# Routed blocks in three parts, layer norm of narrow rows in the block, layer-norm statistics aggregated by GpSimd

## Chip, cores and metric

The kernel runs on one core of a Trainium2 chip. The metric is device time in microseconds, from the first to the last instruction and what lies around it; lower is better. Before the change the median of three runs is 584.21 us (584.05 to 585.17).

## What is computed

`x` is 128 batches of 64 tokens of 128 numbers, 8192 tokens in all. The reference adds two branches to it:

```
x = x + xattn(layernorm(x), ctx, ctx, mask, ...)      # 16 heads of 8, causal and key mask, position table on q and k
x = x + ffn(layernorm(x), wg1, bg1, wg2, w_in, w_out)

layernorm(x) = (x - mean(x)) / sqrt(var(x) + 1e-5)
ffn:  g = gelu(xt @ wg1 + bg1);  probs = softmax(g @ wg2)       # 8 experts
      gates = probs of the two largest, 0 elsewhere
      h = gelu(einsum('nd,edh->enh', xt, w_in))                 # hidden 256
      y = einsum('ne,end->nd', gates, einsum('enh,ehd->end', h, w_out))
```

## The kernel before

**Attention.** The tokens are 64 tiles of 128 (two batches each), in 16 stages of four tiles. Each engine's program is written out by hand as a loop over stages and, within, over the four tiles `u`; semaphores order the engines. Per tile, TensorE makes scores and mask into PSUM, VectorE takes row maxima and subtracts them, ScalarE takes exponentials, TensorE transposes the probabilities, ScalarE copies them out, TensorE multiplies with the values, and VectorE divides (`normalise`: a reciprocal and a product). TensorE projects, and VectorE adds the residual into `rows` (`residual`). VectorE's queue within a stage: at `u` 0 it also adds positions, makes the mask and takes `bn_stats` of the stage two ahead (`ln1_stats`, L806); at `u` 1 it handles the token positions of an older stage, aggregates those statistics (`ln1_variance`, four `bn_aggr`, L811), and takes the statistics of the stage behind (`ln2_stats`, L857); at `u` 2 it takes gate logits and aggregates the second statistics (`ln2_variance`, L862). GpSimd turns mean and variance into a scale and a shift (`rstd_1`, L1185 to L1190, and `rstd_2`, L1218 to L1223: add, multiply, power, multiply on four numbers a partition), ScalarE applies them (`ln1_norm`, L671; `ln2_norm`, L678).

**Routing.** The two chosen experts of a token make one of 28 bins. Every bin has a region in the scratch tensor `routed_rows`, and each token is one row there: its normalised 128 numbers, the residual `x1` (128), eight gates and the token number, 265 numbers in all (`RW`). GpSimd scatters the rows with one indirect DMA per tile (L1248) as soon as the positions in the bins are counted.

**Blocks.** The rows are worked off in 91 blocks of 128, each of one bin: SyncE loads a block (`load_group`, L342), TensorE transposes it (L560), VectorE copies that out of PSUM (`xbT_evac`, L1118), TensorE does the up projections with the block's two experts (eight matmuls, L569), ScalarE applies gelu, TensorE does the down projections (eight matmuls, L580), VectorE weights and adds them (`gated`, L1140 and L1144), and GpSimd scatters the rows to `out` (L1285). The loads go round a ring of ten buffers, so that of block b waits until block b-10 is done. TensorE's order is up(b+1), transpose(b+2), down(b); VectorE's is the gates of b, copy of b+2, `gated(b)`, and then what `behind_gated` hangs there.

Which bin a block belongs to stands in tables that VectorE makes in a chain of small steps (`blocks_of_bins`, `ends_of_bins`, `bins_of_blocks`), TensorE turns (`turn_table`, L493), and VectorE writes (`write_tables`, L971 to L974). There are two parts. The first 24 blocks are full ones that the first 13 stages fill. The other 67 come from all stages; their tables are made behind blocks 6 to 10. The last block of a bin is not full: SyncE stores a block of padding rows behind each bin's end (`pad_regions`, L322, 28 stores, in four quarters ahead of the load groups at blocks 16, 20 and 24), and the first load of the second part waits for all of these.

Of the kernel before, what the change touches and what calls it, by code (L numbers as in the profile page):

```python
# [16 lines left out]
P = 128  # L17
# [5 lines left out]
N = B * L  # L23
# [32 lines left out]
GROUPS = [(p, b, min(GB, PART_OF[p] + NBS[p] - b)) for p in range(2) for b in range(PART_OF[p], PART_OF[p] + NBS[p], GB)]  # L56
PADS_BEFORE = (4, 5, 6, 6)
# [14 lines left out]
def build(nc, x, ctxT, mask, wqT, bq, wkT, bk, wvT, bv, woT, bo, wg1, bg1, wg2, w_in, w_out, out):  # L72
# [39 lines left out]
    with ExitStack() as ctx:  # L112
# [3 lines left out]
        def sem(name):  # L116
# [30 lines left out]
        stat1, mv1, rstd1 = sb("stat1", [P, U, 6]), sb("mv1", [P, U, 2]), sb("rstd1", [P, U])  # L147
        xn = sb("xn", [P, U, D])
        minus_half, eps_s = sb("minus_half", [P, U]), sb("eps_s", [P, U])
        minus_one = sb("minus_one", [P, U])  # L150
        var1, shift1 = sb("var1", [P, U]), sb("shift1", [P, U])
        xT = sb("xT", [P, U * P])
# [11 lines left out]
        stat2, mv2 = sb("stat2", [P, U, 6]), sb("mv2", [P, U, 2])  # L164
        var2, rstd2, shift2 = sb("var2", [P, U]), sb("rstd2", [P, U]), sb("shift2", [P, U])
        rows = sb("rows", [P, RR, U, RW])
        xt2 = sb("xt2", [P, U * P])
        hid_s = sb("hid_s", [P, P])
# [8 lines left out]
        (s_st2, s_mv2, s_va2, s_r2, s_xn2, s_rt, s_rte, s_rg, s_rge, s_rl, s_lsh, s_rex, s_ch, s_sel, s_rank,  # L177
         s_pos, s_gate, s_pch, s_left, s_two, s_chosen) = (sem(n) for n in (
             "ln2_bn", "ln2_stats", "ln2_var_eps", "ln2_rstd", "rows_normed", "xn2_transposed", "xt2_ready",
# [8 lines left out]
        (s_zero, s_stat, s_xn, s_cp, s_neg, s_xt, s_xTs, s_k, s_kev, s_q, s_qev, s_v, s_vev,   # L188
         s_sc, s_bqs, s_max, s_sub, s_exp, s_pt, s_ptev, s_pv, s_rden, s_norm, s_y, s_xres, s_res, s_bvb, s_cv, s_cvec, s_r1, s_st1, s_cv_ps, s_va1, s_mh) = (sem(n) for n in (
             "zeroed", "ln1_stats", "xn_ready", "ctx_k_ready", "negmask_ready", "xT_in_psum", "xT_ready",  # L190
# [29 lines left out]
        xb = sb("xb", [P, RX, RW])  # L220
        xbT = sb("xbT", [P, RH, BLK])
# [9 lines left out]
        s_wi = sem("w_in_copied")  # L231
        s_ysc = [sem(f"out_rows_scattered{i}") for i in range(RY)]
# [4 lines left out]
        TBK, UBK, DBK, TABLE = [SA, SB], [PTA, PTB], [XB, W0], [W0, W1]  # L237
# [5 lines left out]
        with nc.Block() as block:  # L243
# [3 lines left out]
            def _(sp):  # L247
# [66 lines left out]
                def pad_regions(first):  # L314
                    _, values = nc.values_load_multi_w_load_instructions(  # L315
                        tails[0:1, first:first + NP // 4], engines=[mybir.EngineType.SP], min_val=0, max_val=ROWS - BLK,
                        skip_runtime_bounds_check_because="made on the chip by counting into existing regions")
                    for k in range(NP // 4):
                        start = (first + k) * REG
                        at = nc.s_assert_within(values[k], start, start + N,  # L320
                                                skip_runtime_bounds_check_because="a region holds all tokens")
                        sp.dma_start(rows_d[bass.ds(at, BLK), :].rearrange("(a r) w -> a (r w)", a=16),  # L322
                                     pad_c.ap().rearrange("(a r) w -> a (r w)", a=16)).then_inc(s_pad, 16)

                def load_group(g):
# [18 lines left out]
                for g in range(len(GROUPS)):  # L344
                    for quarter, at in enumerate(PADS_BEFORE):
                        if at == g:
                            if quarter == 0:
                                sp.wait_ge(s_tails, 1)
                            pad_regions(quarter * NP // 4)
                    load_group(g)  # L350
# [6 lines left out]
            def _(pe):  # L357
# [98 lines left out]
                def transpose_rows(r):  # L456

                    pe.wait_ge(s_xn2, r + 1)
                    for u in range(U):
                        last = nc.tensor.transpose(W1[:, u * P:(u + 1) * P], rows[:, r % RR, u, 0:D], ident[:, :])  # L460
# [29 lines left out]
                def turn_table(p):  # L490
                    pe.wait_ge(s_spread, p + 1)
# [64 lines left out]
                def transposes(b):  # L556
                    pe.wait_ge(s_xb[b % RX], 16 * (b // RX + 1))
                    if b > 1:
                        pe.wait_ge(s_bte, b - 1)
                    nc.tensor.transpose(TBK[b % 2][:, 0:BLK], xb[:, b % RX, 0:D], ident[:, :]).then_inc(s_bt, 1)  # L560
# [24 lines left out]
                def behind_up(b):  # L585
# [5 lines left out]
                    if b == 9:  # L591
                        turn_table(1)

# [37 lines left out]
            def _(act):  # L631
# [43 lines left out]
                def ln2_norm(r):  # L675
                    act.wait_ge(s_r2, r + 1)
                    for u in range(U):
                        last = nc.scalar.activation(rows[:, r % RR, u, 0:D], rows[:, r % RR, u, X1:X1 + D], ACT.Identity,  # L678
                                                    bias=shift2[:, u:u + 1], scale=rstd2[:, u:u + 1])
# [122 lines left out]
            def _(dve):  # L802
                def ln1_stats(s):
                    dve.wait_ge(s_x[s % RING], 16 * (s // RING + 1))
                    for u in range(U):
                        last = nc.vector.bn_stats(stat1[:, u, :], x_in[:, s % RR_X, u, :])  # L806
                    last.then_inc(s_st1, 1)

                def ln1_variance():
                    for u in range(U):  # L810
                        last = nc.vector.bn_aggr(mv1[:, u, :], stat1[:, u, :])  # L811
                    last.then_inc(s_stat, 1)
# [41 lines left out]
                def ln2_stats(r):  # L854
                    dve.wait_ge(s_res, 4 * r + 4)
                    for u in range(U):
# [3 lines left out]
                def ln2_variance():  # L860
                    for u in range(U):
                        last = nc.vector.bn_aggr(mv2[:, u, :], stat2[:, u, :])  # L862
                    last.then_inc(s_mv2, 1)
# [64 lines left out]
                def blocks_of_bins(p):  # L928
# [5 lines left out]
                    nc.vector.tensor_scalar(blocks_f[:, 0, :], count[:, :], 1.0 / BLK, (BLK - 1) / (2.0 * BLK) * (1 if p else -1),  # L934
# [43 lines left out]
                def start_second_part():  # L978
                    nc.vector.tensor_scalar(taken[:, :], cum[:, len(SHIFTS) % 2, LEAD - 1:LEAD + NP], float(NA), None, ALU.min
                                            ).then_inc(s_used, 1)  # L980
                    dve.wait_ge(s_used, 1)
                    nc.vector.tensor_tensor(used[:, :], taken[:, 1:NP + 1], taken[:, 0:NP], ALU.subtract).then_inc(s_used, 1)
                    dve.wait_ge(s_used, 2)
                    dve.wait_ge(s_tabd, 1)
                    nc.vector.scalar_tensor_tensor(out=first_row[:, 0:NP], in0=used[:, :], scalar=float(BLK),
                                                   in1=first_row[:, 0:NP], op0=ALU.mult, op1=ALU.add).then_inc(s_used, 1)
                    dve.wait_ge(s_used, 3)

# [8 lines left out]
                dve.wait_ge(s_st1, 1)  # L997
                ln1_variance()
# [8 lines left out]
                dve.wait_ge(s_st1, 2)  # L1007
                dve.wait_ge(s_r1, 1)
                ln1_variance()
# [8 lines left out]
                def body(s, i, par):  # L1018
                    for u in range(U):
# [16 lines left out]
                        if u == 1 and ahead:  # L1036
                            dve.wait_ge(s_st1, s + 3)
                            dve.wait_ge(s_r1, s + 2)
                            ln1_variance()
# [298 lines left out]
```

## Time and profile before

| | us |
|---|---|
| median of three runs | 584.21 |
| the profiled execution | 584.39 |
| its span | 582.6 |
| TensorE matmul, busy | 497.4 (85%) |
| VectorE, busy | 472.5 (81%) |
| ScalarE, busy | 391.4 (67%) |
| GpSimd, busy | 272.4 (47%) |

The page's slices show two phases. From about 40 us to 360 us VectorE is at nine tenths or more; from there on TensorE is, with VectorE at about six tenths. Between them lies a stretch in which no engine is full.

```profile
PE   2789998888988988988888887877888999999991
DVE  6589999999999999999999999876654666666661
POOL 5222234373373473463563443268552555555552
PEclk9999999999999999999999999798998999999996
```

The profile's names are PE for TensorE, DVE for VectorE, ACT for ScalarE, POOL for GpSimd and SP for SyncE; SPq is SyncE's queue of DMA issues. L numbers are lines of the kernel before. In "idle before" the part behind the arrow is what ended the wait.

### The profile page before, as it was taken

To read this page: it belongs to the slowest core of one execution; us is meant where nothing else is said; L and a number is where in the kernel's file an instruction comes from. 1 tells how busy PE (TensorE), PEld (TensorE's weight loads), DVE (VectorE), ACT (ScalarE), POOL (GpSimd) and SP (SyncE) were. 2 spreads that over 40 slices of the span, in tenths; PEclk is the share of its full clock that TensorE was granted. 3 is DMA by queue.
4 is the path that set the end of the run, shared out by engine and by line. 5 is a ranking of instruction groups with operands and counts; after the bars stand their busy time and mean duration, and the time that the engine had idled before them with its cause. 6 is when DMAs were issued, how large, how long until landed. Compare 5 with 4: busy or idle time off the path is not lost.

```text
span 582.6 us, 19119 instructions
## 1 busy us (share of the span) xinstructions
PE 497.4 (85%) x6643; PEld 376.4 (65%) x6643; DVE 472.5 (81%) x1587; ACT 391.4 (67%) x723; POOL 272.4 (47%) x451
## 2 busy tenths in 40 slices
PE   2789998888988988988888887877888999999991
PEld 0355665555554655645546555667888999999991
DVE  6589999999999999999999999876654666666661
ACT  2556887868878878877877868593563666666660
POOL 5222234373373473463563443268552555555552
PEclk9999999999999999999999999798998999999996
DMA  4345202311312312212110210335655333333200
GB/s 124 78 132 159 73 15 59 88 53 56 86 53 60 84 55 60 71 60 67 49 36 23 59 39 33 101 95 162 182 166 135 99 105 112 108 97 94 77 12 1
DMA packets 41806, 46.86 MB, mean 80 GB/s; under 512 B 9738, under 2 KB 33555, under 8 KB 41248
## 3 DMA queue, kind: packets, MB, share of 16 engines
q1 hardware_dynamic: 34016, 32.14, 21.1%
q0 software_dynamic: 5984, 12.90, 6.5%
q8 instruction: 55, 0.90, 0.7%
q10 hardware_dynamic: 1712, 0.59, 0.4%
q14 instruction: 39, 0.32, 0.2%
HBM read 28.52 MB, written 18.58 MB: 81 GB/s over the span
## 4 chain that ended last, share of the span: by engine, by line
DVE 38%; PE 28%; issue 17%; SPq 10%; DMA 2%; ACT 2%; POOL 1%; POOLq 0%; ACTq 0%; DVEq 0%
PE bank L580 11%; PE probs_t L569 11%; DVE smax L829 11%; DVE rden L841 8%; SPq L263 4%; DVE rows L851 3%; SPq L322 2%; DVE stat L857 2%; DVE left L898 1%; DVE stat L806 1%; DVE negmask L823 1%; PE scores L560 1%; DMA bk_s<-bk 1%; SPq L315 1%; DVE mv L862 1%
## 5 line engine op out<-in xcount | busy, mean ns | idle before, releaser
L1285 POOL DMA_INDIRECT out<-yb,token_row x91 | 89.5, 983 | 84.3 <-DVE token_row L1133 76.4
L767 ACT ACTIVATE hb<-probs_t 128x512 f32<-128x512 f32 x91 | 54.4, 597 | 78.1 <-PE probs_t L569 77.9
L720 ACT ACTIVATE pt<-probs_t 128x1024 f32<-128x1024 f32 x64 | 65.5, 1024 | 60.4 <-PE probs_t L407 60.1
L569 PE MATMUL probs_t<-xbT,wi 128*128 128x128 f32 x728 | 98.3, 279 | 4.3 <-ACT wi L784 3.1
L580 PE MATMUL bank<-wo,hb 128*128 x728 | 98.2, 279 | 0.6 <-ACT hb L767 0.5
L569 PEld LDWEIGHTS probs_t<-xbT,wi 128*128 128x128 f32 x728 | 89.9, 195 | 5.6 <-ACT wi L784 5.4
L580 PEld LDWEIGHTS bank<-wo,hb 128*128 128x128 f32 x728 | 90.2, 195 | 1.0 <-issue 0.9
L391 PE MATMUL scores<-kx,qT 64*64 64x512 f32 x512 | 69.9, 616 | 22.1 <-DVE sm L833 16.8
L829 DVE TENSOR_REDUCE smax<-scores 128x16 f32<-128x1024 f32 x64 | 77.9, 1217 | 9.7 <-PE scores L397 6.9
L1248 POOL DMA_INDIRECT routed_rows<-rows,pos x64 | 64.1, 1002 | 35.8 <-issue 18.1
L833 DVE TENSOR_TENSOR sm<-scores,smax 128x1024 f32<-128x1024 f32 x64 | 78.4, 1224 | 2.2
L1140 DVE SCALAR_TENSOR_TENSOR part<-bank,gate,xb 128x128 f32<-128x128 f32 x91 | 31.9, 350 | 58.7 <-PE bank L580 57.3
L407 PE MATMUL probs_t<-ident_s,sm 128*128 128x128 f32 x512 | 68.2, 277 | 0.9 <-DMA to_next<-expert_steps 0.6
L655 ACT ACTIVATE sm<-sm 128x1024 f32<-128x1024 f32 x64 | 67.3, 1052 | 0.7 <-DVE sm L833 0.5
L420 PEld LDWEIGHTS bank<-pt,vx 128*32 128x32 f32 x2048 | 31.9, 110 | 51.3 <-DVE onT L843 43.9
L784 ACT COPY wi<-wi_all 128x256 f32 x182 | 63.8, 401 | 0.1
L420 PE MATMUL bank<-pt,vx 128*32 128x64 f32 x2048 | 42.3, 224 | 24.2 <-DVE onT L843 23.3
L1185 POOL TENSOR_TENSOR var<-mv,eps_s 128x4 f32<-128x4 f32 x16 | 3.2, 201 | 123.8 <-DVE mv L811 119.1
L407 PEld LDWEIGHTS probs_t<-ident_s,sm 128*128 128x128 f32 x512 | 58.0, 142 | 4.8 <-issue 4.2
L841 DVE RECIPROCAL rden<-bank 128x128 f32<-128x128 f32 x64 | 60.0, 938 | 0.3 <-PE bank L425 0.3
L391 PEld LDWEIGHTS scores<-kx,qT 64*64 64x64 f32 x512 | 13.8, 132 | 54.2 <-DVE sm L833 35.6
L425 PE MATMUL bank<-pt,ones_s 128*32 128x128 f32 x1024 | 40.2, 275 | 0.0
(119 smaller groups left out, 869.3 us busy)
## 6 DMA issues: line engine op xcount, KB each, us to landing
xb<-routed_rows SPq DMA_DIRECT2D x91, 132.5 KB, 2.1
ctx_in<-ctx_t SPq DMA_DIRECT2D x16, 256.0 KB, 3.0
x_in<-x SPq DMA_DIRECT2D x16, 256.0 KB, 4.1
kx<-kT SPq DMA_DIRECT2D x248, 16.0 KB
routed_rows<-padding_rows SPq DMA_DIRECT2D x29, 132.5 KB
out<-yb,token_row POOLq DMA_INDIRECT x91, 2.3
mask_in<-mask SPq DMA_DIRECT2D x16, 64.0 KB, 3.8
wi_all<-w_in SPq DMA_DIRECT2D x1, 1024.0 KB, 8.6
```

The costliest lines, as they stand in the source:

```text
L391: nc.tensor.matmul(S_bank[half][b * L:(b + 1) * L, :].rearrange("p (h k) -> p h k", k=L), qT[r, par, o:o + L], kx[r, par, :, o:o + L], sta ...
L407: last = nc.tensor.transpose(PT_bank[j // 4][:, (j % 4) * P:(j % 4 + 1) * P], pr[:, j * P:(j + 1) * P], ident[:, :])
L420: nc.tensor.matmul(XB[g * VB:(g + 1) * VB, b * L:(b + 1) * L], v[:, c:c + VB], pt[:, 2 * g + j, b * L:(b + 1) * L], start=(j == 0 and b == ...
L569: last = nc.tensor.matmul(UBK[b % 2][:, (2 * j + c) * BLK:(2 * j + c + 1) * BLK], wi[:, b % RH, j, c * P:(c + 1) * P], xbT[:, b % RH, :], ...
L580: last = nc.tensor.matmul(DBK[b % 2][:, j * D:(j + 1) * D], hb[:, b % RH, 2 * j + c, :], wo[:, bass.ds(experts[j], 1), c, :].rearrange("p ...
L655: nc.scalar.activation(sm[:, u % 2, :, :], sm[:, u % 2, :, :], ACT.Exp).then_inc(s_exp, 1)
L720: nc.scalar.activation(pt[:, :, :].rearrange("p j q -> p (j q)"), PT2[:, :], ACT.Copy).then_inc(s_ptev, 1)
L829: nc.vector.reduce_max(smax[:, :], S2[:, :].rearrange("p (h k) -> p h k", k=L), AX).then_inc(s_max, 1)
L833: nc.vector.tensor_tensor(sm[:, u % 2, :, :], S2[:, :].rearrange("p (h k) -> p h k", k=L), smax[:, :].unsqueeze(2).broadcast_to([P, H, L]) ...
L841: nc.vector.reciprocal(rden[:, :], XB[:, P:2 * P]).then_inc(s_rden, 1)
L1248: nc.gpsimd.indirect_dma_start(out=rows_d, out_offset=bass.IndirectOffsetOnAxis(ap=pos[:, r % RR, u:u + 1], axis=0), in_=rows[:, r % RR, u ...
L1285: nc.gpsimd.indirect_dma_start(out=out, out_offset=bass.IndirectOffsetOnAxis(ap=token_row[:, b % RY:b % RY + 1], axis=0), in_=yb[:, b % RY ...
```

## The change

1. `bn_aggr` goes from VectorE. GpSimd aggregates the two halves that `bn_stats` leaves (a mean and a sum of squares each) and makes scale and shift in ten steps instead of four. VectorE's statistics now wait until GpSimd has read those of the stage before.
2. A routed row holds `x1`, gates, token number, scale and shift: 139 numbers. ScalarE still normalises the rows for the gate, now into the tile `xn2`. In the blocks VectorE normalises each loaded block (`normalise_rows`, 91 new instructions on 128x128 numbers), three blocks ahead, and TensorE transposes that.
3. The blocks make three parts of 24, 13 and 54. The second, like the first, takes only full blocks, so it needs no padding; the third waits for it. Its tables are made behind blocks 11 to 16. The padding stores follow the loads of blocks 14 to 36, one or two behind each.

```diff
-PART_OF = (0, NA)
-NBS = (NA, NB - NA)
+NM = 13
+PART_OF = (0, NA, NA + NM)
+NBS = (NA, NM, NB - NA - NM)
-X1, GATE, TOK = D, 2 * D, 2 * D + E
-RW = 2 * D + E + 1
+X1, GATE, TOK, RSTD, SHIFT = 0, D, D + E, D + E + 1, D + E + 2
+RW = D + E + 3
-PADS_BEFORE = (4, 5, 6, 6)
+PADS_FROM, PADS_TO = 14, PART_OF[2]
+PADS_DONE = [NP * max(b - PADS_FROM, 0) // (PADS_TO - PADS_FROM) for b in range(PADS_TO + 1)]
...
+                def pad_region(k):
+                    if k == 0:
+                        sp.wait_ge(s_tails, 1)
+                    if k % (NP // 4) == 0:
+                        _, lot["starts"] = nc.values_load_multi_w_load_instructions(
+                            tails[0:1, k:k + NP // 4], engines=[mybir.EngineType.SP], min_val=0, max_val=ROWS - BLK,
...
                 def load_group(g):
...
-                        if p:
+                        if p == 2:
                             sp.wait_ge(s_pad, 16 * (NP + 1))
...
                         sp.dma_start(xb[:, b % RX, :], rows_d[bass.ds(values[k], BLK), :]).then_inc(s_xb[b % RX], 16)
+                        if b < PADS_TO:
+                            for bin_no in range(PADS_DONE[b], PADS_DONE[b + 1]):
+                                pad_region(bin_no)
...
                 def transposes(b):
-                    pe.wait_ge(s_xb[b % RX], 16 * (b // RX + 1))
+                    pe.wait_ge(s_nb, b + 1)
...
+                    if b == 15:
+                        turn_table(2)
...
                 def ln2_norm(r):
                     act.wait_ge(s_r2, r + 1)
+                    if r:
+                        act.wait_ge(s_rt, r)
...
                 def ln1_stats(s):
+                    if s:
+                        dve.wait_ge(s_r1, s)
-                def ln1_variance():
-                    for u in range(U):
-                        last = nc.vector.bn_aggr(mv1[:, u, :], stat1[:, u, :])
-                    last.then_inc(s_stat, 1)
...
-                        if u == 1 and ahead:
-                            dve.wait_ge(s_st1, s + 3)
-                            dve.wait_ge(s_r1, s + 2)
-                            ln1_variance()
-                        if u == 2 and runs(s, 1, NS - 2):
-                            dve.wait_ge(s_st2, s)
-                            if runs(s, 2):
-                                dve.wait_ge(s_r2, s - 1)
-                            ln2_variance()
...
+                    if b == 11:
+                        take_blocks(1)
+                    if b == 12:
+                        blocks_of_bins(2)
+                    if b == 13:
+                        ends_of_bins(2)
+                    if b == 14:
+                        bins_of_blocks(2)
+                    if b == 16:
+                        write_tables(2)
+
+                def normalise_rows(b):
+                    dve.wait_ge(s_xb[b % RX], 16 * (b // RX + 1))
+                    if b >= RH:
+                        dve.wait_ge(s_bt, b - RH + 1)
+                    nc.vector.tensor_scalar(xnb[:, b % RH, :], xb[:, b % RX, X1:X1 + D], xb[:, b % RX, RSTD:RSTD + 1],
+                                            xb[:, b % RX, SHIFT:SHIFT + 1], ALU.mult, ALU.add).then_inc(s_nb, 1)
...
                 normalise(NT - 1)
+                normalise_rows(0)
+                normalise_rows(1)
                 residual(NT - 2)
...
                     behind_xbT(b)
+                    if b + 3 < NB:
+                        normalise_rows(b + 3)
                     gated(b)
...
                 def rstd_1(s):
-                    pool.wait_ge(s_stat, s + 1)
+                    pool.wait_ge(s_st1, s + 1)
+                    means, squares = [stat1[:, :, c] for c in (1, 4)], [stat1[:, :, c] for c in (2, 5)]
+                    nc.gpsimd.tensor_tensor(apart1[:, :], means[0], means[1], ALU.subtract).then_inc(s_va1, 1)
+                    nc.gpsimd.tensor_tensor(var1[:, :], squares[0], squares[1], ALU.add).then_inc(s_va1, 1)
+                    nc.gpsimd.tensor_tensor(sum1[:, :], means[0], means[1], ALU.add).then_inc(s_va1, 1)
+                    pool.wait_ge(s_va1, 8 * s + 1)
+                    nc.gpsimd.tensor_tensor(apart1[:, :], apart1[:, :], apart1[:, :], ALU.mult).then_inc(s_va1, 1)
+                    pool.wait_ge(s_va1, 8 * s + 2)
+                    nc.gpsimd.tensor_scalar(var1[:, :], var1[:, :], 4.0 / D, 4.0 * EPS, ALU.mult, ALU.add).then_inc(s_va1, 1)
+                    pool.wait_ge(s_va1, 8 * s + 5)
+                    nc.gpsimd.tensor_tensor(var1[:, :], var1[:, :], apart1[:, :], ALU.add).then_inc(s_va1, 1)
+                    nc.gpsimd.tensor_scalar(sum1[:, :], sum1[:, :], -1.0, None, ALU.mult).then_inc(s_va1, 1)
+                    pool.wait_ge(s_va1, 8 * s + 6)
+                    nc.gpsimd.tensor_tensor(root1[:, :], var1[:, :], minus_half[:, :], ALU.pow).then_inc(s_va1, 1)
...
+                    nc.gpsimd.tensor_tensor(rstd1[:, :], root1[:, :], root1[:, :], ALU.add)
+                    nc.gpsimd.tensor_tensor(shift1[:, :], sum1[:, :], root1[:, :], ALU.mult).then_inc(s_r1, 1)
```

`rstd_2` changes in the same way and writes scale and shift into the last two columns of `rows`. `take_blocks` is the old `start_second_part` for any part.

## Rows read from the trace of the kernel before

**Rows 1.** Busy time by stretch, all engines; after PEclk the DMA share and GB/s.
```profile
78.00:340.00 262.00, 228.19 (x3784) 144.07 (x3773) 253.12 (x726) 206.84 (x333) 126.98 (x253) 1.00 0.21 57
...
434.00:444.00 10.00, 5.17 (x34) 4.97 (x33) 2.56 (x12) 2.06 (x6) 2.08 (x3) 0.83 0.64 171
```

**Rows 2.** Waits from 78 to 340 us: total us, times, longest.
```profile
DVE mv L862 <- issue: 0.2, 1, 0.2
...
PE bank L420 <- DVE onT L843: 19.9, 23, 1.4
```

**Rows 3.** VectorE in order of time, one attention stage: start, us, instruction, idle before.
```profile
226.79 0.38 DVE L811 BATCH_NORM_AGGREGATE mv<-stat 128x2 f32<-128x6 f32 x4
227.09 0.93 DVE L841 RECIPROCAL rden<-bank 128x128 f32<-128x128 f32 x1
...
232.07 0.37 DVE L862 BATCH_NORM_AGGREGATE mv<-stat 128x2 f32<-128x6 f32 x4
232.35 0.93 DVE L841 RECIPROCAL rden<-bank 128x128 f32<-128x128 f32 x1
```

**Rows 4.** The same view in the last stages, where one aggregation is absent.
```profile
337.51 0.17 DVE L924 CAST pos<-pos_f 128x4 uint32<-128x4 f32 x1
337.59 0.96 DVE L841 RECIPROCAL rden<-bank 128x128 f32<-128x128 f32 x1
```

**Rows 5.** GpSimd in order of time, one call of the scale and shift chain.
```profile
232.51 0.20 POOL L1218 TENSOR_TENSOR var<-mv,eps_s 128x4 f32<-128x4 f32 x1 [0.59 <-DVE mv L862]
232.67 0.20 POOL L1219 TENSOR_TENSOR shift<-mv,minus_one 128x4 f32<-128x4 f32 x1
232.95 1.04 POOL L1221 TENSOR_TENSOR rstd<-var,minus_half 128x4 f32<-128x4 f32 x1
234.07 0.20 POOL L1223 TENSOR_TENSOR shift<-shift,rstd 128x4 f32<-128x4 f32 x1
```

**Rows 6.** Chain of waits before the second part of blocks: start, us, what.
```profile
428.50 1.53 SPq L315
...
433.59 0.50 SPq L322
...
434.27 3.01 DMA routed_rows<-padding_rows
...
437.44 2.15 DMA xb<-routed_rows
```

**Rows 7.** TensorE in order of time, block phase.
```profile
401.27 1.29 PE L569 MATMUL probs_t<-xbT,wi 128*128 128x128 f32 x8
...
416.57 1.06 PE L569 MATMUL probs_t<-xbT,wi 128*128 128x128 f32 x8
...
433.75 1.06 PE L569 MATMUL probs_t<-xbT,wi 128*128 128x128 f32 x8
439.64 0.47 PE L560 MATMUL scores<-ident_s,xb 128*128 128x128 f32 x1 [4.83 <-DMA xb<-routed_rows]
...
444.08 1.06 PE L569 MATMUL probs_t<-xbT,wi 128*128 128x128 f32 x8
```

**Rows 8.** Costs by line and shape: count, busy us, mean ns, idle before.
```profile
L974 DVE TENSOR_TENSOR expert_oh<-bank,routing_s 128x1072 f32<-128x1072 f32 x1 | 1.3, 1267 | 0.0
...
L1010 DVE COPY bvb_s<-bv_s 128x128 f32<-128x128 f32 x1 | 0.2, 194 | 0.0
```

**Rows 9.** SyncE's queue in order of time, merged runs of DMA issues.
```profile
400.11 4.75 SPq L322 DMA_DIRECT2D routed_rows<-padding_rows  x7
...
418.47 2.43 SPq L342 DMA_DIRECT2D xb<-routed_rows  x4
```

**Rows 10.** VectorE in order of time, one late block.
```profile
559.34 0.28 DVE L1118 COPY xbT<-scores 128x128 f32<-128x128 f32 x1
560.29 0.35 DVE L1140 SCALAR_TENSOR_TENSOR part<-bank,gate,xb 128x128 f32<-128x128 f32 x1 [0.67 <-PE bank L580]
```

**Rows 11.** GpSimd in order of time, the same block.
```profile
560.00 0.98 POOL L1285 DMA_INDIRECT out<-yb,token_row  x1 [0.93 <-DVE token_row L1133]
```

More of the change, by code:

```diff
@@ L55 @@
 GB = 4
-GROUPS = [(p, b, min(GB, PART_OF[p] + NBS[p] - b)) for p in range(2) for b in range(PART_OF[p], PART_OF[p] + NBS[p], GB)]
-PADS_BEFORE = (4, 5, 6, 6)
+GROUPS = [(p, b, min(GB, PART_OF[p] + NBS[p] - b)) for p in range(3) for b in range(PART_OF[p], PART_OF[p] + NBS[p], GB)]
+PADS_FROM, PADS_TO = 14, PART_OF[2]
+PADS_DONE = [NP * max(b - PADS_FROM, 0) // (PADS_TO - PADS_FROM) for b in range(PADS_TO + 1)]
 RX = 10
@@ L220, in build @@
         xb = sb("xb", [P, RX, RW])
+        xnb = sb("xnb", [P, RH, D])
         xbT = sb("xbT", [P, RH, BLK])
@@ L311, in _ @@
                     body(s, s // 2, s % 2)
[L314 to L323, printed above, removed]
+                lot = {}
+                def pad_region(k):
[4 more added lines that the diff above has]
+                            tails[0:1, k:k + NP // 4], engines=[mybir.EngineType.SP], min_val=0, max_val=ROWS - BLK,
+                            skip_runtime_bounds_check_because="made on the chip by counting into existing regions")
+                    at = nc.s_assert_within(lot["starts"][k % (NP // 4)], k * REG, k * REG + N,
+                                            skip_runtime_bounds_check_because="a region holds all tokens")
+                    sp.dma_start(rows_d[bass.ds(at, BLK), :].rearrange("(a r) w -> a (r w)", a=16),
+                                 pad_c.ap().rearrange("(a r) w -> a (r w)", a=16)).then_inc(s_pad, 16)
                 def load_group(g):
@@ L459, in transpose_rows @@
                     for u in range(U):
-                        last = nc.tensor.transpose(W1[:, u * P:(u + 1) * P], rows[:, r % RR, u, 0:D], ident[:, :])
+                        last = nc.tensor.transpose(W1[:, u * P:(u + 1) * P], xn2[:, u, :], ident[:, :])
                     last.then_inc(s_rt, 1)
@@ L490, in turn_table @@
                 def turn_table(p):
+                    if p == 2:
+                        pe.wait_ge(s_tabd, 6)
                     pe.wait_ge(s_spread, p + 1)
@@ L556, in transposes @@
                 def transposes(b):
-                    pe.wait_ge(s_xb[b % RX], 16 * (b // RX + 1))
+                    pe.wait_ge(s_nb, b + 1)
                     if b > 1:
                         pe.wait_ge(s_bte, b - 1)
-                    nc.tensor.transpose(TBK[b % 2][:, 0:BLK], xb[:, b % RX, 0:D], ident[:, :]).then_inc(s_bt, 1)
+                    nc.tensor.transpose(TBK[b % 2][:, 0:BLK], xnb[:, b % RH, :], ident[:, :]).then_inc(s_bt, 1)
                 def up(b):
@@ L676, in ln2_norm @@
                     act.wait_ge(s_r2, r + 1)
+                    if r:
+                        act.wait_ge(s_rt, r)
                     for u in range(U):
-                        last = nc.scalar.activation(rows[:, r % RR, u, 0:D], rows[:, r % RR, u, X1:X1 + D], ACT.Identity,
-                                                    bias=shift2[:, u:u + 1], scale=rstd2[:, u:u + 1])
+                        last = nc.scalar.activation(xn2[:, u, :], rows[:, r % RR, u, X1:X1 + D], ACT.Identity,
+                                                    bias=rows[:, r % RR, u, SHIFT:SHIFT + 1],
+                                                    scale=rows[:, r % RR, u, RSTD:RSTD + 1])
                     last = nc.scalar.activation(rows[:, r % RR, :, TOK], token_rows[:, r * U:(r + 1) * U], ACT.Copy)
@@ L855, in ln2_stats @@
                     dve.wait_ge(s_res, 4 * r + 4)
+                    if r:
+                        dve.wait_ge(s_r2, r)
                     for u in range(U):
@@ L858, in ln2_stats @@
                     last.then_inc(s_st2, 1)
[L860 to L863, printed above, removed]
                 def wide(v):
@@ L933, in blocks_of_bins @@
                     dve.wait_ge(s_tab, done + 1)
-                    nc.vector.tensor_scalar(blocks_f[:, 0, :], count[:, :], 1.0 / BLK, (BLK - 1) / (2.0 * BLK) * (1 if p else -1),
+                    nc.vector.tensor_scalar(blocks_f[:, 0, :], count[:, :], 1.0 / BLK, (BLK - 1) / (2.0 * BLK) * (1 if p == 2 else -1),
                                             ALU.mult, ALU.add).then_inc(s_tab, 1)
@@ L1151, in _ @@
                 xbT_evac(1)
+                normalise_rows(2)
                 residual(NT - 1)
```

90 lines of the change are left out of this document (41 added, 49 removed).

## The prediction

> **What bounds the kernel now.** I read the busy times by stretch first, then the waits, then VectorE's order of time in one attention stage, then the chain of waits and TensorE's order of time where attention gives way to the blocks.
>
> From 78 to 340 us (the steady part of attention) VectorE is busy 253.1 of 262 us [rows 1]. Its only listed wait is 0.2 us, while TensorE waits 19.9 us for VectorE's normalised output [rows 2]. So VectorE's queue is the clock of that stretch: an instruction taken out of it shortens the run by the distance between the starts of its neighbours.
>
> In the block phase TensorE sets the pace. The up projections of block 14 and block 23 start at 416.57 and 433.75 [rows 7], so a block costs 17.18 / 9 = 1.91 us. Two places are worse. From the up projection of block 8 (401.27) to that of block 14 (416.57) six blocks take 15.30 us [rows 7] where 11.46 would do: 3.84 us are lost while VectorE builds the tables of the second part between two blocks' work. And at block 24 TensorE idles 4.83 us for a row load [rows 7]. The chain there runs backwards through the load (2.15 us), the landing of the last padding store (3.01 us) and SyncE issuing padding stores 0.68 us apart, after register loads of 1.53 us [rows 6]. Counted in starts, block 25's up projection comes at 444.08 [rows 7] where 433.75 + 2 x 1.91 = 437.57 would be the pace: 6.5 us lost, the matmuls at a lower granted clock behind the idle time (0.83 in this stretch [rows 1]) included.
>
> **The change, part by part.**
>
> *Aggregation leaves VectorE.* Four aggregations of layer norm 1 start at 226.79 and the reciprocal behind them at 227.09; four of layer norm 2 start at 232.07 and the next reciprocal at 232.35 [rows 3]. So they take 0.30 and 0.28 us of queue. Where the first are absent, the reciprocal starts 0.08 us behind the cast [rows 4], which is the normal distance of two such neighbours, so nothing else hides in the 0.30. In the stretch that VectorE bounds there are 11 of the first kind (stages 3 to 13) and 13 of the second (stages 3 to 15): 11 x 0.30 + 13 x 0.28 = 6.9 us. Stage 2 is near a tie of TensorE and VectorE; of its 0.58 us I count half. Together -7.2 us. Bounds: none of it, if another engine is late next, and 8 us. TensorE is next, but it has 262 - 228 = 34 us idle in the stretch [rows 1], nearly all of it waits for VectorE, and the gain takes 7 of that.
>
> *GpSimd does it instead.* The old chain runs from 232.51 to 234.27 us, 1.76 us: independent steps 0.16 us apart, dependent ones 0.28, the power 1.12 [rows 5]. The new one has nine short steps and the power; with the same distances 0.16 x 4 + 0.28 + 0.16 x 2 + 1.12 + 0.16 + 0.20 comes to 2.7 us, so +0.9 us a call, 32 calls. GpSimd is busy 127 of 262 us [rows 1], and each chain now starts behind the statistics, earlier than behind the aggregation, while ScalarE takes the result one or two tiles later. I price it at 0; if every second layer norm came late by 0.9 us it would be +14 at worst, less than nothing is excluded because nobody waits for it now. The added waits of VectorE (statistics wait for the chain of the stage before) and of ScalarE (for the transposes of the rows before) look back nearly a stage; behind them stand the next row maxima and the next exponentials, and they cost 0 as long as that holds.
>
> *Narrow rows.* Every routed row loses 126 of its 265 numbers. Scatters are issued per row and keep their count; loads and padding stores move half the bytes. The load took 2.15 us and the padding landed in 3.01 [rows 6], both mostly latency; neither is on the path once the stall is gone. 0, with -0.5 as the other bound for the first loads.
>
> *Rows normalised in the block.* 91 more VectorE instructions, 128x128 numbers from SBUF to SBUF. The trace has no such operation; the nearest are a copy of that size within SBUF, 0.19 us [rows 8], and the scaled add with a per-row scalar, 0.35 us [rows 10]. I take 0.20, nearest the copy by operands; a gain is excluded, as the layer norm of ScalarE stays for the gate. In the steady block VectorE copies the transposed rows at 559.34 (0.28 us) and then idles 0.67 us until TensorE's down projection ends [rows 10]; the new instruction stands exactly in this hole, three blocks ahead of its transpose. So 0 a block, +0 even at 0.35. Only two of them stand in an exposed place, ahead of the residual of tile 62 with which the block phase begins: 2 x 0.2 less the 0.3 that the last aggregation frees there, +0.1 us.
>
> Here the Trainium skill speaks against the change. GpSimd is in its scatter issue from 560.00 for 0.98 us and idle 0.93 us before that, that is from 559.07 [rows 11]; the new instruction would run from about 559.54 to 559.74, inside that idle time. The Trainium skill ("SBUF — State Buffer", section "SBUF: two separate sides") says that a VectorE instruction that uses both read ports, and a GpSimd instruction, hold a shared port pair exclusively, and the later one is fully blocked; "VectorE: DVE Perf Modes", section "Mode 2×_2P — use both read ports for one tensor", counts fp32 tensor_scalar within SBUF among these. By that rule the instruction costs nothing while it stays in the hole, and the sum is the one below; if it slid behind the start of a scatter issue, the rule would give the last rival.
>
> *Three parts, padding bin by bin.* The padding stores no longer stand in front of block 24's load; they follow the loads of blocks 14 to 36, and only the part from block 37 waits for them. The stall of 6.5 us goes if SyncE keeps up. Its work from block 15 to 36: 22 loads at 2.43 / 4 = 0.61 us, 28 stores at 0.68, four register loads of 1.53, some 3 us for the groups' own values [rows 6, 9]: 41.6 us, against 22 x 1.91 = 42 us of TensorE. It starts when the counts are known, as the first stores did at 400.11 [rows 9], and runs up to ten blocks ahead. Load 36 is free to go when block 26 is done; VectorE wants block 37 at block 34, 8 x 1.91 = 15.3 us later. Two stores (1.4), their landing (3.01) and the load (2.15) take 6.6. What is late next, by 8.7 us of margin, is this same wait, so it shows nowhere. -6.5 us.
>
> *A second table.* The tables of the third part are built by VectorE at blocks 11 to 16 just as those of the second at 6 to 10. The build cost 3.84 us. Its last step writes 67 blocks' one-hot in 1.27 us [rows 8], 19 ns a block, with 0.3 us of smaller writes, of which about 0.4 hides: 1.2; the rest, the chain of small steps and the turn on TensorE, 2.6. Now the chain runs twice (+2.6); the writes of 13 and 54 blocks cost together what one of 67 did, with the small ones again (+0.1); the step that takes the used blocks, 0.66 us as three dependent small ones, hides in the hole but for 0.1; and in these crowded blocks the hole is full, so the new 0.2 us instruction shows in some of them (+0.4). +3.2 us, between 1.5 (the chain hides as TensorE is ahead) and 6.
>
> Sum against the profiled execution's own time of 584.39 (span 582.6, 1.8 around it): -7.2 + 0.1 - 6.5 + 3.2 = -10.4, 574.0. The median of the runs shown is 0.2 lower, so 573.8.
>
> **The rivals.**
>
> *The tables eat the stall's gain.* Two builds and the instruction in the crowded blocks push TensorE back by all of 6.5. For it: VectorE was already the late one there. Against: the second chain is the first over again, and that cost 3.84 with its long write. Time: 584.2 - 7.1 = 577.1.
>
> *Attention gives only half.* VectorE stops being the bound when 0.58 us a stage goes, because ScalarE or GpSimd's longer chain turns up. For it: GpSimd is busy 1.8 us more in each stage. Against: one wait of 0.2 us in 262. Time: 573.8 + 3.6 = 577.4.
>
> *It doesn't do what it says.* SyncE falls behind (its 41.6 us against 42 has no slack of its own), so the padding is still what block 37 waits for. The stall moves there: 573.8 + 6.5 = 580.3 at most.
>
> *Slower.* The new instruction takes far longer than its rows' kin, by waiting for GpSimd's scatter issue (0.98 + 0.2 = 1.2 us). It decides from 0.67 us on, where the hole is full; then each of the 66 blocks from 25 on loses 0.5: +33, 607; from 0.83 us on the change is a loss. For it: no such pair is in the trace. Against: GpSimd is idle in the very hole.
>
> **How the numbers follow.** My forecast 0.62, own range 570.5 to 576.5; tables 0.12; attention 0.11; padding 0.07; slower 0.06, and 0.02 for more than I summed. The range of 8 in 10 takes in the tables and attention cases: 569.5 to 580. A change under 0.2% (1.2 us) can't be told from none here. Faster 0.90 (the first four cases nearly whole), same 0.03 (two of them together), slower 0.07.
>
> **What would show it.** VectorE's reciprocal right behind the cast and behind the shifted logits, and attention stages 0.58 us shorter with VectorE still without waits: right on the first term. No TensorE idle time at block 24, none at 37, and the padding landed some 8 us before load 37 is wanted: right on the second. Two dents of 3 to 4 us at blocks 9 to 13 and 15 to 19: right on the third. A new instruction of about 0.2 us with idle time behind it in late blocks: right on the hole; one that ends together with a scatter issue would be the slower case. The forecast is wrong if late blocks take more than 1.91 us, or if TensorE waits for a row load anywhere after block 10.

## The result, and the profile after

The changed kernel takes 588.24 us (median of 20 runs, 585.91 to 590.37) where the kernel before, run beside it, takes 584.29 (20 runs, 582.88 to 588.89): a ratio of 1.0055, 95% interval 1.0038 to 1.0072. By the ratio it is 3.2 us slower (1.0055 x 584.29 less 584.29); the forecast was 10.4 us faster. The profiled execution of the changed kernel took 585.7 us with a span of 583.9, a little below the quickest of its 20 runs.

Up to block 37 the run went nearly as forecast. TensorE in order of time shows it (start, us, instruction, idle time before), first for the changed kernel:

```profile
370.74 1.13 PE L579 MATMUL probs_t<-xbT,wi 128*128 128x128 f32 x8 [0.49 <-issue]
...
392.55 0.21 PE L487 MATMUL bank<-sel,tri_s 128*128 128x112 f16 x1 [1.96 <-POOL sel L1262]
...
394.99 1.13 PE L579 MATMUL probs_t<-xbT,wi 128*128 128x128 f32 x8
...
402.18 0.55 PE L503 MATMUL bank<-ident_s,spread_out 128*128 128x128 f32 x3 [0.86 <-DVE spread_out L972]
...
416.76 0.52 PE L503 MATMUL bank<-ident_s,spread_out 128*128 128x128 f32 x3 [0.95 <-DVE spread_out L972]
...
423.02 1.13 PE L579 MATMUL probs_t<-xbT,wi 128*128 128x128 f32 x8 [0.86 <-ACT wi L799]
...
457.22 1.05 PE L579 MATMUL probs_t<-xbT,wi 128*128 128x128 f32 x8
459.83 1.13 PE L579 MATMUL probs_t<-xbT,wi 128*128 128x128 f32 x8 [0.56 <-ACT wi L799]
...
561.60 1.13 PE L579 MATMUL probs_t<-xbT,wi 128*128 128x128 f32 x8 [0.74 <-ACT wi L799]
...
569.26 1.06 PE L579 MATMUL probs_t<-xbT,wi 128*128 128x128 f32 x8
```

and the same view of the kernel before, beside [rows 7]:

```profile
375.88 1.13 PE L569 MATMUL probs_t<-xbT,wi 128*128 128x128 f32 x8 [0.49 <-issue]
...
397.66 0.21 PE L479 MATMUL bank<-sel,tri_s 128*128 128x112 f16 x1 [2.21 <-POOL sel L1233]
...
426.17 1.06 PE L569 MATMUL probs_t<-xbT,wi 128*128 128x128 f32 x8
...
466.95 1.06 PE L569 MATMUL probs_t<-xbT,wi 128*128 128x128 f32 x8
...
567.61 1.06 PE L569 MATMUL probs_t<-xbT,wi 128*128 128x128 f32 x8
```

The L579 and L569 rows among these are the up projections of blocks 0, 8 (after; 401.27 before [rows 7]), 19, 37, 38 and 86 (both after) and 90. The lead of the changed kernel is 5.1 us at block 0, 6.3 at block 8, 3.2 at block 19 and 9.7 at block 37. From there it melts: groups start at 37, 41, 45 and so on, and at each of the 13 from 37 to 85 TensorE idles 0.55 to 0.87 us ahead of the next up projection (only the last group, of two blocks, shows none). From 459.83 to 561.60 there are 48 blocks in 101.77 us, 8.48 for four, where 4 x 1.90 = 7.6 is the pace. Block 90 comes 1.65 us later than before. So 9.7 + 1.65 = 11.4 us are lost behind block 37, 0.9 us a group.

The busy times by stretch say the same (after PEclk: DMA share, GB/s). The stretch of the old stall, 434 to 444, is full now; the late one, where the kernel before has TensorE busy 114.00 of 114, is not:

```profile
78.00:340.00 262.00, 233.30 (x3874) 147.38 (x3867) 252.61 (x649) 210.14 (x338) 153.92 (x396) 1.00 0.19 47
434.00:444.00 10.00, 10.00 (x92) 10.00 (x91) 7.55 (x37) 6.49 (x18) 5.00 (x6) 1.00 0.44 119
456.00:570.00 114.00, 105.51 (x921) 103.42 (x920) 80.14 (x378) 63.95 (x161) 53.15 (x55) 1.00 0.19 49
```

and the late stretch in the kernel before:

```profile
456.00:570.00 114.00, 114.00 (x1022) 113.88 (x1021) 71.27 (x359) 70.45 (x176) 59.01 (x61) 1.00 0.32 86
```

What stands in TensorE's way is no matmul and no semaphore, but the register load with which its queue reads the experts' numbers of a group (8 numbers for four blocks). These loads aren't counted as busy, so no list of busy groups has them; asked for by tile, they appear (count: min/median/max in ns, first and last start). The kernel before:

```profile
L550 PEldq TENSOR_LOAD <-expert_table x23: 587/591/837, 374.9 to 564.3; - x23
L329 SPq TENSOR_LOAD <-row_table x23: 296/303/672, 370.2 to 548.2; - x23
```

and the changed one, the last two lines for TensorE's queue from 360 to 425 us (the groups at blocks 0 to 16) and around block 37:

```profile
L789 ACTq TENSOR_LOAD <-expert_table x24: 546/1757/1895, 365.6 to 563.0; - x24
L560 PEldq TENSOR_LOAD <-expert_table x24: 543/1932/2100, 369.8 to 567.9; - x24
L339 SPq TENSOR_LOAD <-row_table x24: 281/865/930, 364.7 to 550.1; - x24
...
L560 PEldq TENSOR_LOAD <-expert_table x5: 590/595/791, 369.8 to 417.4; - x5
L560 PEldq TENSOR_LOAD <-expert_table x2: 543/1244/1944, 456.0 to 457.7; - x2
```

On both queues that are in the two views the median read has become about three times as long: 0.59 to 1.93 us on TensorE's, 0.30 to 0.87 on SyncE's. ScalarE's, 1.76 here, was 0.64. The reads of the first part are as short as ever. The one at 457.7, the first of the third part, lasts 1.94, to 459.64, and the up projection behind it starts at 459.83.

### The profile page after: what moved, and what is told of

It reads as the page before. It is cut to its first block, busy times and chain, and to the rows that moved or that the text cites. A ratio compares the mean times of both kernels' runs of the same rounds, so it can differ in the third digit from the quotient of the medians.

```text
span 583.9 us, 19410 instructions
## 1 busy us (share of the span) xinstructions
PE 498.1 (85%) x6646; PEld 374.6 (64%) x6646; DVE 493.0 (84%) x1571; ACT 391.3 (67%) x723; POOL 305.6 (52%) x641
## 4 chain that ended last, share of the span: by engine, by line
DVE 38%; PE 28%; issue 19%; SPq 7%; ACT 3%; DMA 1%; POOL 1%; ACTq 0%; DVEq 0%; POOLq 0%
PE probs_t L579 12%; DVE smax L841 11%; PE bank L590 10%; DVE rden L853 9%; SPq L270 4%; DVE rows L863 2%; ACT wi L799 2%; DVE stat L871 2%; DVE stat L823 1%; DVE negmask L835 1%; DVE left L907 1%; PE scores L570 1%; DMA bk_s<-bk 1%; PE probs_t L415 1%; PE scores L399 1%
## 5 line engine op out<-in xcount | busy, mean ns | idle before, releaser
L579 PE MATMUL probs_t<-xbT,wi 128*128 128x128 f32 x728 | 98.2, 278 | 13.9 <-ACT wi L799 12.9
L579 PEld LDWEIGHTS probs_t<-xbT,wi 128*128 128x128 f32 x728 | 88.5, 192 | 18.0 <-ACT wi L799 17.2
L590 PE MATMUL bank<-wo,hb 128*128 x728 | 96.4, 276 | 0.6 <-ACT hb L782 0.5
L590 PEld LDWEIGHTS bank<-wo,hb 128*128 128x128 f32 x728 | 88.5, 192 | 1.0 <-issue 0.9
L1195 POOL TENSOR_TENSOR apart<-stat 128x4 f32<-128x4 f32 x16 | 3.2, 203 | 72.9 <-DVE stat L823 72.9
```

The lines of the kernel that those rows point to most:

```text
L579: last = nc.tensor.matmul(UBK[b % 2][:, (2 * j + c) * BLK:(2 * j + c + 1) * BLK], wi[:, b % RH, j, c * P:(c + 1) * P], xbT[:, b % RH, :], ...
L590: last = nc.tensor.matmul(DBK[b % 2][:, j * D:(j + 1) * D], hb[:, b % RH, 2 * j + c, :], wo[:, bass.ds(experts[j], 1), c, :].rearrange("p ...
```

## The experiments

All ratios are against the kernel before on the same chip. "The changed kernel" is written first in each diff unless another is named.

**Only the cut of the groups.** The third part stays at block 37, but its groups end at multiples of four: 37 to 39, then 40 to 43, and so on.

```
-GROUPS = [(p, b, min(GB, PART_OF[p] + NBS[p] - b)) for p in range(3) for b in range(PART_OF[p], PART_OF[p] + NBS[p], GB)]
+GROUPS = []
+for p in range(3):
+    b = PART_OF[p]
+    while b < PART_OF[p] + NBS[p]:
+        n = min(GB - b % GB, PART_OF[p] + NBS[p] - b)
+        GROUPS.append((p, b, n))
+        b += n
```

> The changed kernel with one difference: in the third part the experts' numbers are read in groups cut at block numbers divisible by four (37 to 39, then 40 to 43 and so on) instead of 37 to 40, 41 to 44. The same numbers are read, with one read fewer to none more. Theory A (where a group starts in the table sets what the register read costs: 0.59 us on TensorE's queue for the groups of the first two parts, 1.94 us for those from block 37 on): the reads of the third part fall back to about 0.6 us, TensorE no longer idles in front of every fourth up projection, the 10 to 11 us lost from block 38 on come back, and the time is 573 to 576 us, ratio to before 0.981 to 0.986. Theory B (something else in the third part, such as the new VectorE instruction or its waits, holds TensorE back, and the long reads only go along with it): no more than 2 us come back, 584 to 588 us.

575.98 us (573.87 to 580.74), ratio 0.9864 (0.9796 to 0.9932). With not one instruction fewer the kernel goes from slower than before to 8 us faster. Against the changed kernel that is 0.9864 / 1.0055 = 0.981, 11 us, about what the trace lost behind block 37. TensorE's and ScalarE's reads:

```profile
L795 ACTq TENSOR_LOAD <-expert_table x24: 546/624/1471, 364.7 to 552.5; - x24
L566 PEldq TENSOR_LOAD <-expert_table x24: 545/592/1561, 369.3 to 557.5; - x24
```

The median is back at 592 ns; the one long read left is that of the group at 37.

**The kernel before with the first part one block shorter.** Nothing of the change is in it; only its second part's groups start at 23, 27, ... instead of 24, 28.

```
-NA = 24
+NA = 23
```

> The kernel before with a first part of 23 blocks instead of 24, so that all groups of its second part start at blocks 23, 27, 31 and so on; nothing of the change is in it. Theory A: its 17 reads go from 0.59 to about 1.9 us on TensorE's queue, and at 0.7 to 0.8 us of TensorE idle time each the kernel gets 11 to 14 us slower, 595 to 598 us. Theory B (the change's own instructions make the reads slow): 584 to 586 us, the one block that changes its part being all there is.

599.71 us (598.4 to 600.07), ratio 1.0263 (1.0225 to 1.0302): 15.4 us slower, 1.7 us above the upper end of what was expected. Its 17 groups at the 0.9 us of the changed kernel make 15.3. So neither the third part nor anything new in the change is needed for the loss. TensorE's reads and its waits from 456 to 575 us (total, times, longest):

```profile
L550 PEldq TENSOR_LOAD <-expert_table x23: 590/1944/2038, 375.5 to 575.6; - x23
...
PE probs_t L569 <- ACT wi L784: 8.5, 14, 0.8
```

**A middle part of 12 blocks.** The changed kernel with its third part at block 36.

```
-NM = 13
+NM = 12
```

> The changed kernel with a second part of 12 blocks instead of 13, so that the third starts at block 36 and no group is short. Theory A: the reads cost 0.6 us throughout, one read fewer than in the changed kernel, 573 to 576 us, and the padding, stored behind 22 loads instead of 23, still lands before block 36 is wanted. Theory B: 584 to 588 us.

576.07 us (574.87 to 577.11), ratio 0.9859 (0.9819 to 0.99). One block moved from the second part to the third is worth 11 us. Its reads on TensorE's queue are short throughout, 0.59 us at the median and 0.84 at most.

**Groups at 38, 42, 46, ...** Theory A has two forms: a read is short from a start at a multiple of four blocks, or already from every second block. The first experiment's kernel with another offset tells them apart.

```
-        n = min(GB - b % GB, PART_OF[p] + NBS[p] - b)
+        n = min(GB - (b - (2 if p == 2 else 0)) % GB, PART_OF[p] + NBS[p] - b)
```

> The changed kernel with the groups of the third part cut at 38, 42, 46 and so on (block number two above a multiple of four). Theory A1 (a group of eight numbers is cheap only if it starts at a multiple of its own 32 bytes in the table): the reads stay at 1.9 us or go above, and the time stays at 584 to 590 us. Theory A2 (a start at a multiple of 16 bytes is enough): about 0.6 us a read and 573 to 577 us. Theory B: as the changed kernel, 584 to 588 us, whatever the reads cost.

575.89 us (575.2 to 577.74), ratio 0.9864 (0.9824 to 0.9905): every second block is enough for TensorE and ScalarE. SyncE's queue reads another table with half the bytes a block, and there the same starts are not enough:

```profile
L795 ACTq TENSOR_LOAD <-expert_table x25: 512/627/760, 365.6 to 554.4; - x25
L566 PEldq TENSOR_LOAD <-expert_table x25: 542/591/791, 369.9 to 559.1; - x25
L345 SPq TENSOR_LOAD <-row_table x25: 273/862/918, 364.2 to 543.3; - x25
```

Block 38 lies 304 bytes into the experts' table (8 bytes a block) and 152 into the row table (4 bytes): 304 is a multiple of 16, 152 is not. Block 37 gives 296 and 148, neither one; blocks 36 and 40 give one in both. So the runs fit one statement, short from a multiple of 16 bytes. It also says that SyncE's long reads cost nothing: this kernel has them.

**Which queue's long read is it?** The waits of TensorE name ScalarE's copy of the expert's weights, and ScalarE's reads are long too. Two mirror images of the first experiment's kernel, in which one engine alone keeps the groups at 37, 41, ...:

```
                 def experts_of(g):
-                    p, first, n = GROUPS[g]
+                    p, first, n = OFF_GROUPS[g]
...
-                for g, (p, first, n) in enumerate(GROUPS):
+                for g, (p, first, n) in enumerate(OFF_GROUPS):
```

where OFF_GROUPS is the list of the changed kernel, on ScalarE in the one and on TensorE in the other.

> The kernel with its third part's groups cut at multiples of four, except that ScalarE keeps its own groups at 37, 41, 45, ... The waits of TensorE in the changed kernel name ScalarE's copy of the expert's weights as what they waited for. Theory A (the time is TensorE's own register read; ScalarE's, though as long, lies in its idle time): ScalarE's reads 1.8 us, TensorE's 0.59, time 574 to 577.5. Rival S (ScalarE's long read delays the copy, and TensorE waits for that, as the rows name it): 13 to 14 group starts at 0.56 to 0.87 us each and more, 583 to 588.

> The kernel with its third part's groups cut at multiples of four, except that TensorE keeps its own groups at 37, 41, 45, ...; the mirror image of the run with ScalarE's. Theory A: TensorE's reads 1.93 us, ScalarE's and SyncE's short, and 8.5 to 12 us come back: 584 to 588. Rival S: 574 to 577.5. If both engines' reads have to be long for the whole loss, both runs lie between, at about 580.

ScalarE's alone: 578.74 us (576.14 to 580.32), ratio 0.9911 (0.9879 to 0.9943), 1.2 us above the band. TensorE's alone: 586.86 (585.24 to 590.18), ratio 1.0044 (1.002 to 1.0067). TensorE's waits from 456 to 570 us with ScalarE's reads long (the median on TensorE's queue is 0.59 us):

```profile
L796 ACTq TENSOR_LOAD <-expert_table x24: 547/1778/1892, 366.9 to 553.4; - x24
...
PE probs_t L586 <- ACT wi L806: 0.3, 1, 0.3
```

and with TensorE's (on ScalarE's queue 0.63):

```profile
L567 PEldq TENSOR_LOAD <-expert_table x24: 544/1933/2087, 371.7 to 572.4; - x24
...
PE probs_t L586 <- ACT wi L806: 8.6, 13, 0.9
```

With ScalarE's reads short the profile still names ScalarE's copy, 8.6 us in 13 waits; with them long, the waits are gone. The name is that of the last semaphore that came, not of the cause, which is TensorE's own read. Whether ScalarE's adds a little (its median lies 2.8 us above that of the first experiment, the intervals overlap) stays open.

**The three edits apart.** Each in the kernel before, by itself, with the lines at its core; the third with groups cut at multiples of four, so that the reads stay short.

```
 (statistics alone)      -  last = nc.vector.bn_aggr(mv1[:, u, :], stat1[:, u, :])   and the chain on GpSimd in its place
 (narrow rows alone)     -RW = 2 * D + E + 1
                         +RW = D + E + 3            and normalise_rows(b) in the blocks
 (three parts alone)     -NBS = (NA, NB - NA)
                         +NBS = (NA, NM, NB - NA - NM)   and the padding bin by bin
```

> The kernel before with the statistics' aggregation on GpSimd alone; parts, padding and rows as before. Theory A (the attention gain seen in the changed kernel is VectorE's freed time): twelve stages at 0.53 us each less some 1 us lost as stage 2 begins, so the score maximum of the last tile starts 5 to 6 us earlier and the time is 5 to 6 us below that of the kernel before, 578 to 579.5; the stall at block 24 stays at about 6.5 us, because table and scatter move forward together. Rival B: the gain needs the narrow rows too (VectorE frees time but the rows' normalisation holds the stage): at most half of it, 581 to 582. On the 1.2 us lost as stage 2 begins: if GpSimd's new work causes it, it shows here between tiles 6 and 8; if the rows' new layout does, it does not, and the gain is 6.5 to 7.

578.4 us (576.84 to 581.85), ratio 0.9883 (0.9857 to 0.9909): by the ratio 6.8 us faster, by the medians 5.7. The stall is still there; TensorE idles 3.92 us in it:

```profile
436.81 0.33 PE L561 MATMUL scores<-ident_s,xb 128*128 128x128 f32 x1 [3.92 <-DMA xb<-routed_rows]
```

> The kernel before with narrow rows and the normalisation in the block alone. Theory A (the new VectorE instruction of 0.34 us lies in VectorE's idle time of 0.67 us a block): within 0.6 us of the kernel before, 583.5 to 585, with the stall at block 24 kept; VectorE's idle time ahead of the down projection's part falls to about 0.4 us. Rival B (the longer chain from a block's rows to its transpose shows wherever the rows come late): some 0.3 us at the first block and at each return from a stall, and blocks of the two tables' stretches pay 0.3 us each, 586 to 588. Rival C (VectorE's time isn't free at all): 91 times 0.34, 615.

585.72 us (582.55 to 587.77), ratio 1.0016 (0.9996 to 1.0036): 0.7 us above its band, and no difference from before that can be told. VectorE in a late block, with 0.42 us of idle time left as expected:

```profile
449.87 0.35 DVE L1153 SCALAR_TENSOR_TENSOR part<-bank,gate,xb 128x128 f32<-128x128 f32 x1 [0.42 <-PE bank L583]
```

> The kernel before with the three parts and the padding bin by bin alone, the third part's groups cut at multiples of four so that the register reads stay short; statistics and rows as before. Theory A (the stall of about 6.5 us at block 24 goes, the second table costs 3.2 us among the first part's blocks): 3.3 us less, 580 to 582. Rival B (the dents of the second table come from the other edits, the VectorE instruction in the block and the shorter lead of the attention): the stall's whole gain remains, 577 to 578.5. Rival C (without the shorter rows the padding scatter is late for block 24 again): no gain, 584 to 587.

581.79 us (578.81 to 585.1), ratio 0.9958 (0.9936 to 0.998): 2.5 us faster, where the stall alone would give 6.5. The dents of the second table are in it without the other edits, for instance (start, us, instruction, idle before)

```profile
430.14 1.13 PE L580 MATMUL probs_t<-xbT,wi 128*128 128x128 f32 x8 [0.86 <-ACT wi L797]
```

The three ratios multiply to 0.9857; the three edits together with short reads measured 0.9859 and 0.9864. So, within the 0.2 to 0.3% that each of the three intervals leaves, the parts add up, and the slow reads are the one thing that the sum of the parts lacks.

## Why the prediction was wrong

**The step that failed** is the one on the three parts, in the clause "some 3 us for the groups' own values": it priced the groups' register reads on SyncE's queue alone, at their old length, and gave TensorE's and ScalarE's nothing. Only TensorE's decide. With the third part at block 37 its reads take 1.93 us instead of 0.59; of the 1.34 more, 0.9 shows in each of 13 groups, 11.4 us in all. No rival named it; the last line of the text did ("wrong if late blocks take more than 1.91 us": they take 8.48 / 4 = 2.12). The kernel before showed two lengths for one form of read, and the prediction quoted the longer, 1.53 us [rows 6], without asking why: the four reads of the padding's counts, seven numbers of four bytes each, took 1.05 us from the start of their table and 1.53 to 1.55 from bytes 28, 56 and 84.

**Attention** went as argued, at 0.53 us a stage instead of 0.58. VectorE's row maximum of tile 12 and of tile 60, before:

```profile
78.48 1.22 DVE L829 TENSOR_REDUCE smax<-scores 128x16 f32<-128x1024 f32 x1
...
344.90 1.22 DVE L829 TENSOR_REDUCE smax<-scores 128x16 f32<-128x1024 f32 x1
```

and after, with the two places of [rows 3]:

```profile
79.19 1.22 DVE L841 TENSOR_REDUCE smax<-scores 128x16 f32<-128x1024 f32 x1
...
224.35 0.17 DVE L933 CAST pos<-pos_f 128x4 uint32<-128x4 f32 x1
224.43 0.96 DVE L853 RECIPROCAL rden<-bank 128x128 f32<-128x128 f32 x1
...
229.34 0.19 DVE L884 TENSOR_TENSOR lg<-bank,r_max 128x32 f32<-128x32 f32 x1
229.44 0.95 DVE L853 RECIPROCAL rden<-bank 128x128 f32<-128x128 f32 x1
...
339.21 1.22 DVE L841 TENSOR_REDUCE smax<-scores 128x16 f32<-128x1024 f32 x1
```

266.42 us have become 260.02 over 12 stages. The reciprocals stand 0.08 and 0.10 us behind their neighbours, VectorE stays busy 252.61 of 262 us, and GpSimd's longer chain (busy 127 to 154 us) holds up nobody. Of the -7.2 forecast, -5.1 is left at block 0. The 12 stages give 6.4; tile 12 already starts 0.7 us late, and from tile 60 to block 0 another 0.5 us go (31.53 us instead of 30.98; the experiments took 31.2 to 32.5, so this can't be laid on one edit). As to the 0.7: TensorE waits for the keys' load as stage 2 begins, 0.9 us before and 2.3 after. That is not to be laid on an edit: with the attention as before it was 1.4 us in the kernel with the first part one block shorter and 2.4 with the three parts alone; with the statistics alone and with the narrow rows alone it was 2.8 each. What sets it stays open.

**A gain that was not in the sum.** From block 0 to block 8 the changed kernel takes 24.25 us, the one before 25.39. Before, TensorE idled 2.21 us for GpSimd's selection at 397.66, its granted clock from 394 to 404 us was 0.83, and the eight matmuls behind the wait took 1.66 us. After, the same wait is there, 1.96 us at 392.55, but the clock stays at 1.00 from 389 to 399, and the eight matmuls take 1.14. Nothing ties this to the change, so it is luck: in the kernel with only the cut of the groups mended the wait is 1.96 us too, and the clock 0.83. Of the lead of 9.7 us at block 37, 1.1 is this.

**The second table** cost in sum what was priced (its parts were not measured apart): from block 8 to block 19 28.03 us (394.99 to 423.02) where the kernel before takes 24.90, +3.1 for +3.2. The dents are where the prediction put them, the turns at 402.18 and 416.76 among them.

**The stall** is gone. From block 19 to 37 there are 18 blocks in 34.20 us, 1.90 each, against 40.78 before: -6.6 for -6.5. The margin was over-rated. SyncE issues the last stores at 442.04 and load 37 at 445.25, VectorE normalises block 37 at 451.05:

```profile
442.04 1.19 SPq L332 DMA_DIRECT2D routed_rows<-padding_rows  x2
445.25 23.80 SPq L352 DMA_DIRECT2D xb<-routed_rows  x14
```

With 1.9 us from issue to landing (the page's median of these loads) that leaves 3.9 us, not 8.7.

**The new VectorE instruction** takes 0.34 us, not 0.20; it was the upper bound that held. In the steady blocks it stands in the hole, which shrinks from 0.67 [rows 10] to 0.41, and so it costs nothing there:

```profile
452.94 0.34 DVE L1120 TENSOR_SCALAR xnb<-xb 128x128 f32<-128x128 f32 x1
453.70 0.35 DVE L1149 SCALAR_TENSOR_TENSOR part<-bank,gate,xb 128x128 f32<-128x128 f32 x1 [0.41 <-PE bank L590]
```

By the copy it was priced too low, by the scaled add of its own shape right; the copy of [rows 8] spreads a single column over 128, so it was no near kin. Where TensorE is not late, GpSimd's issues lie behind the instruction (455.29, 0.98 us, after 0.91 idle). But in other blocks the two meet, and the slower case of the prediction is there in small, an instruction that ends together with a scatter issue:

```profile
460.98 0.98 POOL L1314 DMA_INDIRECT out<-yb,token_row  x1 [0.92 <-DVE token_row L1142]
461.32 0.34 DVE L1120 TENSOR_SCALAR xnb<-xb 128x128 f32<-128x128 f32 x1
...
477.75 0.98 POOL L1314 DMA_INDIRECT out<-yb,token_row  x1 [0.91 <-DVE token_row L1142]
478.17 0.61 DVE L1120 TENSOR_SCALAR xnb<-xb 128x128 f32<-128x128 f32 x1
```

The first starts 0.34 us into an issue and takes its usual time. The second starts 0.42 us into one and ends at 478.78, 0.05 us behind it. Eleven of the 91 end so, after 0.38 to 0.61 us; those that start up to 0.38 us into an issue are not delayed. All eleven together lost 1.6 us of VectorE, and the only wait of TensorE for this instruction that the trace lists is 1.1 us ahead of block 0. Of the blocking that the prediction quotes the trace thus shows a part: the instruction waits for the issue's end, but only where it starts late enough in the issue; that the shared port is what it waits for is not shown apart. The rival's price is small: no instruction took the 0.67 us from which the prediction let it cost something.

With the reads short the kernel measures 575.9 to 576.1 us: 2 us above the forecast and inside its range. The terms were right to that; the omission was worth more than five times as much.

## What to carry to other kernels

When a change moves where a loop's groups begin, price everything that is read from those places again, on every queue: a read into registers has a length of its own, stands in no list of busy groups, and holds up all that its queue has behind it. When an idle time repeats with the period of a loop, look at what the waiting engine itself does once a period, before believing the releaser's name; moving one engine's period alone settles it. And when one kind of instruction shows two lengths in the trace of before, find out what sets them before pricing more of it.

## What the runs showed of the hardware

A register read's length depends on where in the table it starts. On TensorE's queue eight numbers take 0.59 us from a multiple of 16 bytes into the table and 1.93 otherwise; on SyncE's four numbers take 0.30 and 0.865. The count matters too, and not only by its size: from a multiple of 16 bytes three numbers took 0.67 us on SyncE's queue, longer than four, and six took 0.84 on TensorE's, longer than eight (the last groups of the kernel before, of three blocks, the longest reads in its two lines above). An estimate that fits these reads, and the padding's seven numbers in 1.05 us from the start of their table: 0.30 us for each whole four from a multiple of 16 bytes, and 0.22 to 0.27 for every other number. The Trainium skill ("DMA: Bandwidth & Descriptors", section "Latency and other measured facts") gives a register load a floor of about 600 ns: the short read of eight numbers agrees with 0.59, the short one of four, 0.30, lies below, and the long ones show that the start counts as well as the floor.
